# Attention sums of two chunks in five as 16-bit products of a high and a low part

## What was changed

Chunks 1 and 3 of each tile's five (counted from 0) are summed another way. ScalarE writes the weighted values, divided by 2048, rounded to 16 bits (the high part), VectorE subtracts 2048 times that from the fp32 values and writes the rest in 16 bits (the low part), and TensorE multiplies the bf16 one-hot with both at once: one product of 202 columns per group, a chunk step later (lag 4). The bf16 one-hots of these chunks are kept in buffers of their own and are not widened. At the end of a tile ScalarE copies the high sums out with a factor of 2048 and GpSimd adds them. Values, exponents and degrees carry constant factors so that both parts fit 16 bits. The parts lie in `aT`, whose row of ones is written again after the loop.

```diff
+    def low_part(X, e):
+        v.wait_ge(k.w_hi.sem, k.w_hi.at(X, nth(e)))
+        v.scalar_tensor_tensor(w_parts[:, :, 0, :], w_parts[:, :, 1, :], -LO, wv[e % 2][:], ALU.mult,
+                               ALU.add).then_inc(k.w_lo.sem, 1)
...
     def vector_step(X, c, first=False, chunks=CP):
+        for x, e in lagged(X, c, 4, first, chunks):
+            if is_split(e):
+                low_part(x, e)
         for x, e in lagged(X, c, 2, first, chunks):
             score(x, e)
...
+        pool.tensor_tensor(sums[b][:], sums[b][:], high_sums, ALU.add).then_inc(k.w_added.sem, 1)
...
     def total(X, e):
+        if is_split(e):
+            pe.wait_ge(k.w_lo.sem, k.w_lo.at(X, nth(e)))
+            pe.wait_ge(k.hot.sem, k.hot.at(X, e))
+            for g in range(CHUNK):
+                t = pe.matmul(pr[:, 0:2 * P].rearrange("p (w n) -> p w n", w=2)[:, :, 0:AV],
+                              hs_of(e)[:, g].rearrange("p a t -> p (a t)"), w_parts[:, g, :, :],
+                              start=False, stop=True, skip_group_check=True)
+            t.then_inc(k.summed.sem, 1)
+            return
...
     def tensor_step(X, c, first=False, chunks=CP):
...
+        for x, e in lagged(X, c, 4, first, chunks):
+            if is_split(e):
+                total(x, e)
         for x, e in lagged(X, c, 3, first, chunks):
-            total(x, e)
+            if not is_split(e):
+                total(x, e)
...
     def exponent(X, e):
         i = e % 2
         a.wait_ge(k.clipped.sem, k.clipped.at(X, e))
-        a.wait_ge(k.summed.sem, k.summed.at(X, e - 2))
+        if (e - 2) % CHUNKS in SPLIT:
+            x, e2 = (X, e - 2) if e >= 2 else (X - 1, e - 2 + CP)
+            a.wait_ge(k.w_lo.sem, k.w_lo.at(x, nth(e2)))
+        else:
+            a.wait_ge(k.summed.sem, k.summed.at(X, e - 2))
...
+    def high_part(X, e):
+        a.wait_ge(k.weighted.sem, k.weighted.at(X, e))
+        a.wait_ge(k.summed.sem, k.summed.at(X, e - (SPLIT[-1] - SPLIT[0] or CHUNKS)
+                                            if e % CHUNKS == SPLIT[-1] else e - CHUNKS + (SPLIT[-1] - SPLIT[0])))
+        a.activation(w_parts[:, :, 1, :], wv[e % 2][:], ACT.Copy, scale=1.0 / LO).then_inc(k.w_hi.sem, 1)
...
     def widen(X, e):
+        if is_split(e):
+            a.wait_ge(k.wide.sem, k.wide.at(X, e - 1))
+            a.sem_inc(k.wide.sem, 1)
+            return
...
     def copy_sums(X, e):
...
+        a.activation(high_sums, pr[:, P:P + AV], ACT.Copy, scale=LO)
         a.activation(sums[b][:], pr[:, 0:AV], ACT.Copy).then_inc(k.totalled.sem, 1)
...
     def scalar_step(X, c, first=False, chunks=CP):
...
         for x, e in lagged(X, c, 2, first, chunks):
             exponent(x, e)
+        for x, e in lagged(X, c, 3, first, chunks):
+            if is_split(e):
+                high_part(x, e)
         for x, e in lagged(X, c, 1, first, chunks):
             evacuate(x, e)
             widen(x, e)
```

More of the change, by code:

```diff
@@ L1 @@
+import math
 from contextlib import ExitStack
@@ L56 @@
 CLIP = 10.0
+SPLIT = (1, 3)
+BY_W = 2.0 * LO
 FULLEST = 255.5
@@ L94, in at, with __init__ @@
         return X * self.per + (e + 1 + self.base)
+class BeatAgain(Beat):
+    def __init__(self, k, old, n, per):
+        self.sem, self.base, self.per = old.sem, n, per
+        k.sigs.append(self)
 class Kernel:
@@ L607, in units @@
         v.reciprocal(per_unit[:], unit[:]).then_inc(k.q_per.sem, 1)
-        v.tensor_tensor(k.score_unit[:], unit[:, 0:1], unit[:, 1:2], ALU.mult).then_inc(k.q_per.sem, 1)
-        v.tensor_copy(k.v_unit[:], unit[:, 2:3])
+        v.scalar_tensor_tensor(k.score_unit[:], unit[:, 0:1], TOP, unit[:, 1:2], ALU.mult, ALU.mult).then_inc(k.q_per.sem, 1)
+        v.tensor_scalar(k.v_unit[:], unit[:, 2:3], TOP, None, ALU.mult)
         v.wait_ge(k.q_per.sem, k.q_per.at(2))
@@ L1118, in attention_signals @@
     k.added = k.sig("added")
+    k.w_hi, k.w_lo, k.w_added = (BeatAgain(k, old, GROUPS, n) for old, n in (
+        (k.bt, 2 * len(SPLIT)), (k.val, 2 * len(SPLIT)), (k.prod, 2)))
     k.row_out, k.col_out = ([Beat(k, f"at_{x}{b}", n) for b in range(2)] for x, n in (("row_out", 16 * CHUNKS + 16), ("col_out", 16)))
@@ L1139, in attention_and_adjacency @@
     hs = [k.buf(ctx, f"hs{i}", [P, CHUNK, P // 2, 2], BF16) for i in range(2)]
-    hs_wide = [k.buf(ctx, f"hs_wide{i}", [P, CHUNK, P], F32) for i in range(HOMES)]
+    hs_wide = [None if i in SPLIT else k.buf(ctx, f"hs_wide{i}", [P, CHUNK, P], F32) for i in range(HOMES)]
+    hs_kept = {c: k.buf(ctx, f"hs_kept{c}", [P, CHUNK, P // 2, 2], BF16) for c in range(CP) if c % CHUNKS in SPLIT}
+    w_parts = k.aT[0][:, 0:CHUNK * AV].bitcast(F16).rearrange("p (g w n) -> p g w n", g=CHUNK, w=2)
+    high_sums = k.aT[1][:, 0:AV]
+    log_by = k.buf(ctx, "log_by", [P, 1], F32)
     hd = [k.buf(ctx, f"hd{i}", [P, CHUNK, HIGH_D, LOW_D // 2, 2], BF16) for i in range(2)]
@@ L1211, in sync_step, with is_split, nth, hs_of @@
                 store_turned(x, e // CHUNKS)
+    def is_split(e):
+        return e % CHUNKS in SPLIT
+    def nth(e):
+        return (e // CHUNKS) * len(SPLIT) + SPLIT.index(e % CHUNKS)
+    def hs_of(e):
+        return hs_kept[e] if is_split(e) else hs[e % 2]
+    def low_part(X, e):
+        v.wait_ge(k.w_hi.sem, k.w_hi.at(X, nth(e)))
+        v.scalar_tensor_tensor(w_parts[:, :, 0, :], w_parts[:, :, 1, :], -LO, wv[e % 2][:], ALU.mult,
+                               ALU.add).then_inc(k.w_lo.sem, 1)
     def score(X, e):
@@ L1267, in one_hots @@
         v.wait_ge(k.wide.sem, k.wide.at(X, e - 2))
+        if is_split(e):
+            v.wait_ge(k.summed.sem, k.summed.at(X, e - CP))
         row_of = [P, CHUNK, P // 2, 2]
-        v.tensor_tensor(hs[i][:], k.count1[:].rearrange("p (a t) -> p a t", t=2).unsqueeze(1).to_broadcast(row_of),
+        v.tensor_tensor(hs_of(e)[:], k.count1[:].rearrange("p (a t) -> p a t", t=2).unsqueeze(1).to_broadcast(row_of),
                         ss[b][:, 0, g, :].unsqueeze(2).to_broadcast(row_of), ALU.is_equal).then_inc(k.hot.sem, 1)
@@ L1311, in denominate @@
         k.settle(pool)
-        pool.tensor_scalar(rden[b][:], sums[b][:, D:D + HEADS], EPS_ATT, None, ALU.add).then_inc(k.denom.sem, 1)
+        pool.tensor_tensor(sums[b][:], sums[b][:], high_sums, ALU.add).then_inc(k.w_added.sem, 1)
+        pool.wait_ge(k.w_added.sem, k.w_added.at(X, b))
+        k.settle(pool)
+        pool.tensor_scalar(rden[b][:], sums[b][:, D:D + HEADS], BY_W * EPS_ATT, None, ALU.add).then_inc(k.denom.sem, 1)
         k.settle(pool)
@@ L1373, in total @@
             t = pe.matmul(pr[:, 0:AV], hs_wide[e % HOMES][:, g, :], wv[i][:, g, :],
-                          start=g0 + g == 0, stop=g0 + g == GROUPS - 1)
+                          start=g0 + g == 0, stop=True, skip_group_check=True)
         t.then_inc(k.summed.sem, 1)
@@ L1384, in build @@
                 pe.wait_ge(k.out_c.sem, k.out_c.at(X, u - 2))
-            of, to = hs[i][:, g].rearrange("p a t -> p (a t)"), hd[i][:, g].rearrange("p a b t -> p (a b t)")
+            of, to = hs_of(e)[:, g].rearrange("p a t -> p (a t)"), hd[i][:, g].rearrange("p a b t -> p (a b t)")
             pe.matmul(pc[u % 2][:, part * P:(part + 1) * P], of, to, start=True,
@@ L1410, in exponent @@
         a.wait_ge(k.clipped.sem, k.clipped.at(X, e))
-        a.wait_ge(k.summed.sem, k.summed.at(X, e - 2))
+        if (e - 2) % CHUNKS in SPLIT:
[3 more added lines that the diff above has]
+            a.wait_ge(k.summed.sem, k.summed.at(X, e - 2))
         a.activation(wv[i][:, :, D:D + HEADS], sc[i][:].rearrange("p (g h) -> p g h", h=HEADS), ACT.Exp,
-                     scale=k.score_unit[:]).then_inc(k.exped.sem, 1)
+                     bias=log_by[:], scale=k.score_unit[:]).then_inc(k.exped.sem, 1)
     def copy_q(X, b):
@@ L1432, in copy_kv @@
             a.activation(flat(kv[i][:, 2 * n:2 * n + count, :]), pk[n][:, 0:count * 2 * D],
-                         ACT.Copy).then_inc(k.kv_out.sem, 1)
+                         ACT.Copy, scale=1.0 / TOP).then_inc(k.kv_out.sem, 1)
     def copy_sums(X, e):
@@ L1438, in copy_sums @@
         a.wait_ge(k.normed.sem, k.normed.at(X, b - 2))
+        a.wait_ge(k.w_added.sem, k.w_added.at(X, b - 1))
+        a.activation(high_sums, pr[:, P:P + AV], ACT.Copy, scale=LO)
         a.activation(sums[b][:], pr[:, 0:AV], ACT.Copy).then_inc(k.totalled.sem, 1)
@@ L1471, in vector @@
         for i in range(2):
-            v.memset(wv[i][:, :, AV - 1:AV], 1.0).then_inc(k.av_set.sem, 1)
+            v.memset(wv[i][:, :, AV - 1:AV], LO).then_inc(k.av_set.sem, 1)
         turned = HIGH_D // 2
@@ L1476, in vector @@
         v.tensor_scalar(flat(lows[:]), k.count1[:, 0:LOW_D], 1.0, None, ALU.subtract).then_inc(k.av_set.sem, 1)
-        v.wait_ge(k.av_set.sem, k.av_set.at(5))
-        paired(v, vector_step, meanwhile=first_norm, until=last_chunks + 2)
+        v.memset(log_by[:], math.log(BY_W)).then_inc(k.av_set.sem, 1)
+        v.wait_ge(k.av_set.sem, k.av_set.at(6))
```

(12 more changed lines are left out.)

## What the kernel has to compute

```python
q = (embeds[rows] @ qW).reshape(e, HEADS, dh)
k = (embeds[cols] @ kW).reshape(e, HEADS, dh)
v = (embeds[cols] @ vW).reshape(e, HEADS, dh)
scores = jnp.clip(jnp.einsum('ehd,ehd->eh', q, k), -10.0, 10.0)
exp_s = jnp.exp(scores)
norms = jax.ops.segment_sum(exp_s, rows, num_segments=nvar)[rows]
w = exp_s / (norms + 1e-08)
res = jax.ops.segment_sum(w[:, :, None] * v, rows, num_segments=nvar).reshape(nvar, d)
```

## Baseline

| | before |
|---|---|
| time, median of 3 (lowest to highest) | 3923.09 us (3922.31 to 3923.29) |
| the profiled execution, time / span | 3923.84 / 3921.8 us |
| TensorE busy over the span | 3832.9 us (98%) |
| VectorE busy | 1713.3 us (44%) |
| ScalarE busy | 1387.4 us (35%) |
| GpSimd busy | 603.1 us (15%) |

### One profiled run, no edit

How to read it: one execution, slowest core, us unless ns; L and a number is a source line. 1 busy time by engine, 2 the same in 40 slices (tenths; PEclk the granted TensorE clock), 3 DMA queues, 4 the chain that set the end, 5 groups by cost and what they waited for, 6 DMA issues and landing times.

```text
span 3921.8 us, 122765 instructions
## 1 busy us (share of the span) xinstructions
PE 3832.9 (98%) x45431; PEld 3646.3 (93%) x45431; DVE 1713.3 (44%) x4298; ACT 1387.4 (35%) x4250; POOL 603.1 (15%) x728
## 2 busy tenths in 40 slices
PE   5899999999999999999999999999999998999999
PEld 4799999999856669999999999999999998999999
DVE  9999999999953324222222222222222222331211
ACT  6878888888731102221222122212221221111110
POOL 1056666666600000000000000000000000000000
PEclk9999999999999999999999999999999999999999
DMA  3089999999943334555555555555555555666675
GB/s 66 21 200 233 233 238 231 234 233 233 244 140 113 111 102 177 201 205 205 201 201 203 205 201 202 204 205 201 202 203 205 201 202 175 204 220 212 208 216 159
DMA packets 440692, 749.99 MB, mean 191 GB/s; under 512 B 200491, under 2 KB 332203, under 8 KB 440536
## 3 DMA queue, kind: packets, MB, share of 16 engines
q1 hardware_dynamic: 437738, 744.57, 61.9%
q0 software_dynamic: 1360, 2.79, 0.4%
q10 hardware_dynamic: 1438, 0.37, 0.0%
HBM read 621.77 MB, written 83.32 MB: 180 GB/s over the span
## 4 chain that ended last, share of the span: by engine, by line
PE 93%; DVE 5%; issue 1%; ACT 1%; DMA 0%; POOL 0%; SPq 0%; DVEq 0%; ACTq 0%; POOLq 0%
PE sum L2015 50%; PE sum L1629 20%; PE pk L1350 10%; PE pr L1373 7%; PE pq L1362 3%; PE pc L1386 2%; DVE onerank L884 1%; PE l L526 1%; DVE prodb L874 1%; DVE bt L857 1%; DVE vals L867 0%; PE l L510 0%; PE sum L1840 0%; DVE far L862 0%; DVE H L220 0%
## 5 line engine op out<-in xcount | busy, mean ns | idle before, releaser
L2015 PE MATMUL sum<-u,ring 128*128 128x192 f16 x12005 | 993.8, 246 | 0.0
L2015 PEld LDWEIGHTS sum<-u,ring 128*128 128x128 fp8e4 x12005 | 992.7, 98 | 0.3
L2015 PE MATMUL sum<-y,ring 128*128 128x192 f16 x11662 | 962.9, 246 | 0.0
L2015 PEld LDWEIGHTS sum<-y,ring 128*128 128x128 fp8e4 x11662 | 962.2, 98 | 0.0
L1629 PE MATMUL sum<-u,ring 128*128 128x385 f16 (+1 forms) x4802 | 606.5, 287 | 7.0 <-issue 4.6
L1629 PEld LDWEIGHTS sum<-u,ring 128*128 128x128 fp8e4 x4802 | 434.8, 98 | 167.9 <-issue 7.1
L2024 DVE TENSOR_TENSOR z<-lo,sum 128x96 f32<-128x96 f32 x441 | 112.2, 254 | 985.5 <-ACT lo L2039 985.2
L1350 PE MATMUL pk<-kv,hT 128*128 128x192 f16 x4900 | 486.4, 247 | 1.8 <-DVE hT L1242 1.8
L1350 PEld LDWEIGHTS pk<-kv,hT 128*128 128x128 f16 x4900 | 410.5, 99 | 2.1 <-DVE hT L1242 1.9
L1432 ACT ACTIVATE kvs<-pk 128x384 f32<-128x384 f32 x735 | 303.4, 437 | 110.8 <-PE pk L1350 95.9
L2039 ACT ACTIVATE lo<-sum 128x96 f32<-128x96 f32 x441 | 110.6, 251 | 651.6 <-PE sum L2015 651.3
(11 more groups left out here) (269 smaller groups left out, 3084.0 us busy)
## 6 DMA issues: line engine op xcount, KB each, us to landing
ring<-adjacency_t SPq DMA_DIRECT2D x490, 800.0 KB, 4.3
ring<-adjacency SPq DMA_DIRECT2D x147, 896.0 KB, 4.9
rows<-slot_rows_d SPq DMA_DIRECT2D x249, 320.0 KB, 4.0
adjacency<-row SPq DMA_DIRECT2D x49, 800.0 KB, 4.6
adjacency_t<-col SPq DMA_DIRECT2D x49, 800.0 KB, 4.6
col<-row SPq DMA_TRANSPOSE x245, 4.2
X<-H POOLq DMA_DIRECT2D x7, 336.0 KB, 5.6
X<-in_x_dram SPq DMA_DIRECT2D x6, 336.0 KB, 5.3
```

The source lines that it names most:

```text
L2015: m = pe.matmul(ps[r][:, 0:2 * D], w[:, t // 2, :, t % 2], n["this"][:, t, 0:2 * D], start=t == 0, stop=t == TILES - 1)
```

## On the chip

The edit cost 3.6% of the run time.

| | before | after |
|---|---|---|
| time, median of 4 (lowest to highest) | 3922.92 us (3922.31 to 3923.29) | 4065.8 us (4065.7 to 4066.91) |
| the profiled execution's span | 3921.8 us | 4064.0 us |
| TensorE busy over the span | 3832.9 us (98%) | 3840.0 us (94%) |
| VectorE busy | 1713.3 us | 1799.8 us |
| time of five chunks in attention (one tile) | 17.49 us | 20.38 us |

The ratio of after to before is 1.0363, 95% interval 1.035 to 1.0375: the kernel became 143 us slower. The last row is read from two timelines: before, the queries of a tile are copied at 607.36 and 624.85 us; after, the factors of a tile begin at 607.00 and 627.38. The difference of 2.89 us, times 49 tiles, is 142 us: all but 1 us of the loss lies in the steady loop of attention.

What follows compares the result with a forecast made beforehand. VectorE was to become the bound in attention: about 18 us more from its added work, plus two thirds of up to 50 us of waiting, on the kernel before. Likeliest 3975 us, 8 in 10 between 3938 and 4005.

Steps and rivals of the forecast that it cites:

- 1.2 were taken: VectorE in attention: two added 505-element fp32 subtractions at an estimated 0.6 us each, 1.2 us per five chunks.
- TensorE gives up 0.7 us per split chunk: TensorE in attention: 16-bit products replace fp32 ones in 98 of 245 chunks, saving near 70 us.
- VectorE becomes the bound, by about 18 us: Attention loop: VectorE's 17.85 us replace 17.5 us per five chunks, 49 times, about 18 us slower.
- own work: VectorE in attention: its existing work and small gaps, 16.65 of the 17.5 us per five chunks.
- One wait of 1 us per five chunks, up to 50 us, of which two thirds were taken: VectorE's step start: low part waits for ScalarE's high part behind the exponent, except where the clip is short.
- The strongest way to the other side: Attention loop: half-cost subtraction, high part always in time, 17.3 us per five chunks, 3913 us; faster by over 0.2%: chance 0.08.

## Review

### Why the prediction was right in direction and wrong in size

**What the loss came from.** ScalarE made the high part of a chunk only after the exponent of the next one, which waits for GpSimd's clip, and VectorE's next step began with the low part, which needs the high part. VectorE stood still for about 1 us in two of five chunks (57.8 us of a 600 us stretch). Moving the high part ahead of the exponent on ScalarE, with every operation kept, took the kernel from 4065.8 to 3962.0 us: 104 of the 143 us. That is a net sum: the waits are gone (95.7 us over the whole kernel), the low part takes 669 ns in place of 926 (25 us over 98 chunks), and a 16-bit operation of VectorE takes 558 ns in place of 458 (25 us more over 245). The remaining 38 us are VectorE as the new bound.

**Where the 91 us between the forecast 3975 and the measured 4066 lie.** One tile of the changed kernel takes 20.38 us. VectorE waits 2.01 of them for the high part, where the prediction took two thirds of 1 us: times 49 tiles, 66 us of the miss. The two low parts hold it for 1.69 us, where 1.2 were taken: 24 us. All its other work is 16.68 us, where 16.65 were taken.

**TensorE gives up 0.7 us per split chunk: right.** The 16-bit products of a chunk took 0.62 us where the fp32 ones took 1.31. TensorE's idle time went from nothing to 78.5 us of 600. None of that shortened the loop.

**VectorE becomes the bound, by about 18 us: the right engine once the wait is gone, and too small there.** With the high part made first, VectorE was busy for 593.13 of 600 us and the kernel 38 us slower than before. The low part was sized well for that kernel (0.60 us estimated, 0.67 measured). What grew is VectorE's "own work", taken as a fixed 16.65 us per five chunks. It holds 16-bit operations that stand still while GpSimd weighs, and how often depends on the schedule: the first of them took 473 ns before, 458 in the changed kernel, 558 with the high part first and 632 with no low part at all. 85 ns in 245 chunks are 21 us. A smaller collision comes from the change itself: a split chunk's one-hot that starts 0.19 us behind GpSimd's new addition at the tile's end takes 0.68 us in place of 0.48, about 10 us over 49 tiles; no run took the addition out. Added up, 18, 21 and 10 are 49 us, 11 more than were measured, so these sizes are rough. Cutting the weighing to a quarter brought the operation to 382 ns and the kernel without the low part from 3942.4 to 3896.1 us, while the same cut left the kernel before at 3923.35 us.

**One wait of 1 us per five chunks, up to 50 us, of which two thirds were taken: this step failed.** The chain was described as it happened (reduction, clip, exponent, high part, low part), and a single wait was sized right: 0.96 and 1.05 us were measured. (Some 0.1 us of each is, by estimate, the exponent, which took 407 ns in place of 306.) The count was wrong. The prediction held that the clip would be short ahead of one of the two low parts. In these traces a clip is short (0.56 us) when it follows directly behind a late weighing, long (1.54 us) when it has waited for the reduction and starts along with VectorE's 16-bit operations; one in a tile lies between, at 0.91 us. In the new schedule the pattern repeats in most tiles, and the clips in the two steps ahead of low parts are both long (601.72 and 610.49 us into the changed kernel; the short one at 618.83 falls in a step that no low part follows). So there were two waits, 2.0 us per five chunks, and 95.7 us in all over 98 low parts, where 33 had been forecast. The discount to two thirds had no row behind it.

**Not in the prediction at all: the wait makes the collision.** The exponent that lets the high part begin lets GpSimd's weighing begin too, and so the late low part meets it: 1.16 us in place of 0.70, in one of the two. In the other the weighing is the one that stretches, to 1.45 or 1.16 in place of 1.0. The same shows with 5 elements in place of 505: 0.19 us ahead of the weighing, 0.65 inside it. With the high part first, the low part averaged 669 ns in place of 926. The Trainium skill, "SBUF — State Buffer", section "Who interferes with whom", says that such an instruction, with two SBUF inputs, contends with a GpSimd instruction that reads SBUF, for a port pair that is an exclusive lock; these durations agree.

**The strongest way to the other side**, a subtraction at half price and a high part always in time, giving 3913 us: the second half was brought about by the changed order, the first was not true, and that kernel took 3962 us. Not even the kernel with no low part beat the one before (3942.4 us).

### What to carry to other kernels

When work moves from a full engine to one that is 94% busy, look first at where the new pair of operations stands in each engine's order. A producer placed behind an instruction that waits for something else inherits that wait, and here its place was worth 104 us where its consumer's work was worth about 20 (3962.0 against 3942.4 us with and without it). Follow the chain for every step of the loop's pattern, not for one, before counting how often a wait occurs. And don't take the busy time of an engine that is not the bound as its floor: VectorE operations held up by GpSimd were free here while TensorE set the pace (3923.9 and 3923.35 us with the whole and the short weighing), and were paid for once VectorE did (3942.4 and 3896.1 us).

### What the runs showed of the hardware

- A VectorE operation with two SBUF operands of 5 elements took 0.19 us ahead of GpSimd's weighing and 0.65 us where it began inside it; one of 505 elements 0.70 and 1.16. The delay was 0.46 us for both sizes, with 0.60 and 0.61 us of the weighing left to run. The 16-bit tensor_scalar operation took 0.38 us alone and 0.99 where it began 0.20 us into the weighing.
- The exponent on ScalarE took 306 ns before and 407 ns after, for the same 20 elements, now with a bias read from a buffer beside the scale. The Trainium skill, "ScalarE: Activation LUTs", section "What ACT_TABLE_LOAD costs", gives about 93 ns for each such operand; the 101 ns here agree. No run changed it by itself.
- A GpSimd clip of 20 elements took 0.56 us right behind the weighing and 1.54 us where it started together with VectorE's 16-bit operations, with 0.91 us once in a tile of the changed kernel. No run changed this by itself.
